# Softmax sums in one VectorE reduction, the second shift on GpSimd, and the scan's mask in a PSUM bank

### Which function is being tuned?

```python
scores = jnp.einsum('bhqd,bhkd->bhqk', q, k) / math.sqrt(dk)
sc = jax.nn.softmax(jnp.where(damb, scores, NEG), axis=-1)     # first softmax
sc = sc * smb * damb
distcum = jnp.cumsum(sc, axis=-1)
disttot = jnp.sum(sc, axis=-1, keepdims=True)
dist = jnp.sqrt(jnp.clip((disttot - distcum) * pos, 0.0, None))
te = jnp.clip(jnp.exp(dist * gamma), 1e-05, 100000.0)
scores = jnp.where(damb, jnp.where(smb, scores * te, NEG), NEG)
scores = jax.nn.softmax(scores, axis=-1)                       # second softmax
out = jnp.einsum('bhqk,bhkd->bhqd', scores, v)
```

### What was edited?

The three halving additions on GpSimd go; VectorE sums the 64 keys of each head directly. The second shift moves from VectorE to the end of GpSimd's step. The last exponential is written over its input in SBUF, not to a PSUM bank, and the logits read it from there. The freed bank holds the scan's mask as bytes, filled once at the start.

```diff
+        keep_ps = psK[:, 0:KEEP_COLS]
+        keep_at = keep_ps.bitcast(U8).rearrange("p (m k) -> p m k", m=2)
...
             def decays(i, layer, c, t):
...
-                after(act, logits_done, n)
-                nc.scalar.activation(psE[:], W[t][:], ACT.Exp, scale=-1.0).then_inc(te_done, 1)
+                nc.scalar.activation(W[t][:], W[t][:], ACT.Exp, scale=-1.0).then_inc(te_done, 1)
...
+            setup(nc.vector.tensor_copy(keep_bytes[:], keep[:]))
+            setup(nc.vector.tensor_copy(keep_ps, keep_bytes[:].rearrange("p m k -> p (m k)").bitcast(F32)))
...
             def scan(i, layer, c, t):
...
-                nc.vector.tensor_tensor_scan(W[t][:, ::-1], E[t][:, 1:H * S + 1][:, ::-1], keep[:, BMASK[layer]][:, ::-1],
+                nc.vector.tensor_tensor_scan(W[t][:, ::-1], E[t][:, 1:H * S + 1][:, ::-1], keep_at[:, BMASK[layer]][:, ::-1],
                                              0.0, ALU.add, ALU.mult).then_inc(scan_done, 1)
...
             def den1_of(i, layer, c, t):
-                dve.wait_ge(tree_step, over(tile_no(i, layer, c, t), 3))
-                nc.vector.tensor_reduce(den1[:, t], tree[2][:], AX_X, ALU.add).then_inc(den1_done, 1)
+                dve.wait_ge(exp1_done, tile_no(i, layer, c, t) + 1)
+                nc.vector.tensor_reduce(den1[:, t], per_head(E[t][:, 0:H * S]), AX_X, ALU.add).then_inc(den1_done, 1)
...
-                nc.vector.scalar_tensor_tensor(W[t][:], psE[:], TE_MIN, raw[t][:], ALU.max, ALU.mult).then_inc(logits_done, 1)
+                nc.vector.scalar_tensor_tensor(W[t][:], W[t][:], TE_MIN, raw[t][:], ALU.max, ALU.mult).then_inc(logits_done, 1)
...
-            def shift2(i, layer, c, t):
-                dve.wait_ge(max2_done, tile_no(i, layer, c, t) + 1)
-                nc.vector.tensor_tensor(per_head(W[t][:]), per_head(W[t][:]), over_keys(neg2[:, t]), ALU.add).then_inc(shift2_done, 1)
...
                 stage(i, r, 2, max2)
-                stage(i, r, 2, shift2)
...
+            def shift2(i, layer, c, t):
+                pool.wait_ge(max2_done, tile_no(i, layer, c, t) + 1)
+                nc.gpsimd.tensor_tensor(per_head(W[t][:]), per_head(W[t][:]), over_keys(neg2[:, t]), ALU.add).then_inc(shift2_done, 1)
...
             def step(i, r):
                 stage(i, r, 2, distances)
-                stage(i, r, 1, sums(0))
-                stage(i, r, 1, sums(1))
-                stage(i, r, 1, sums(2))
                 stage(i, r, 1, decayed)
+                stage(i, r, 2, shift2)
```

More of the change, by code:

```diff
@@ L23 @@
 BF16 = mybir.dt.bfloat16
+U8 = mybir.dt.uint8
 P = 128
@@ L34 @@
 VW = 2 * DK + 2
+KEEP_COLS = 2 * H * S // 4
 FC = DFF // P
@@ L195, in build @@
         psO = stack.enter_context(nc.psum_tensor("psO", [P, TOK], F32))
-        psE = stack.enter_context(nc.psum_tensor("psE", [P, TOK], F32))
+        psK = stack.enter_context(nc.psum_tensor("psK", [P, TOK], F32))
         psJ = [stack.enter_context(nc.psum_tensor(f"psJ{n}", [P, TOK], F32)) for n in range(JOB_BANKS)]
@@ L204, in build @@
         keep = sb("keep", [P, 2, H * S])
+        keep_bytes = sb("keep_bytes", [P, 2, H * S], U8)
         decay = sb("decay", [P, L, H * S])
@@ L226, in build @@
         PT = [sb(f"PT{n}", [P, HP, P]) for n in range(2)]
-        tree = [sb(f"tree{n}", [P, H, n]) for n in (32, 16, 8)]
         neg1 = sb("neg1", [P, TB, H])
@@ L276, in build @@
         raw_done = sem("raw_done")
-        tree_step = sem("tree_step")
         den1_done = sem("den1_done")
@@ L732, in _ @@
             dve.wait_ge(setup_pool, KEEP_DONE)
-            def over(n, k):
-                return n * 3 + k
+            setup(nc.vector.tensor_copy(keep_bytes[:], keep[:]))
+            setup(nc.vector.tensor_copy(keep_ps, keep_bytes[:].rearrange("p m k -> p (m k)").bitcast(F32)))
             def max1(i, layer, c, t):
@@ L745, in shift1 @@
                 dve.wait_ge(max1_done, n + 1)
-                after(dve, tree_step, over(n - TB, 1))
+                after(dve, den1_done, n + 1 - TB)
                 nc.vector.tensor_tensor(per_head(E[t][:, 0:H * S]), per_head(psS[t % 2][:]), over_keys(neg1[:, t]),
@@ L914, in _ @@
             pool.wait_ge(setup_dve, SETUP_DVE)
[L916 to L930, removed]
             def decayed(i, layer, c, t):
```

### Where does the old version spend its time?

One profiled execution on the slowest core, in us unless ns is written; L12 is line 12 of the kernel. 1 busy time (PEld: TensorE's weight loads), 2 busy tenths in 40 slices (PEclk: granted clock), 3 DMA queues, 4 the chain that ended last, 5 costly groups with the idle time before them and its releaser, 6 DMA issues.

```text
span 1267.3 us, 23594 instructions
## 1 busy us (share of the span) xinstructions
PE 1105.0 (87%) x6654; PEld 512.4 (40%) x6654; DVE 1100.3 (87%) x2041; ACT 1003.1 (79%) x1845; POOL 904.8 (71%) x993
## 2 busy tenths in 40 slices
PE   3677789999899989989898998989999998999866
PEld 3233344444444444444444444444443444444422
DVE  5676999989898998989899998989899898989561
ACT  2566888888888888888888888888887888888652
POOL 4655978877776877867777787777787687878260
PEclk8779999999999999999999999999999999999977
DMA  5000010100010000000000010001000001000000
GB/s 125 13 17 17 20 25 9 34 17 25 20 30 17 17 27 15 25 23 27 17 26 24 8 32 18 25 18 32 17 20 23 15 25 25 27 18 18 5 13 8
DMA packets 25112, 28.89 MB, mean 23 GB/s; under 512 B 10564, under 2 KB 12532, under 8 KB 25076
## 3 DMA queue, kind: packets, MB, share of 16 engines
q1 hardware_dynamic: 20424, 26.89, 7.9%
q10 hardware_dynamic: 4652, 1.57, 0.7%
HBM read 10.87 MB, written 4.98 MB: 13 GB/s over the span
## 4 chain that ended last, share of the span: by engine, by line
PE 31%; DVE 24%; issue 15%; ACT 14%; POOL 9%; DMA 4%; SPq 2%; DVEq 0%; POOLq 0%; ACTq 0%
POOL tree L928 7%; PE psJ L506 6%; DVE W L756 5%; PE psS L427 5%; DVE neg L777 4%; DVE W L773 4%; PE psJ L497 4%; ACT vx L627 3%; DMA xT<-in_x 3%; DVE E L748 3%; DVE neg L741 3%; PE psO L453 2%; PE psJ L470 2%; PE psT L382 2%; POOL W L943 2%
## 5 line engine op out<-in xcount | busy, mean ns | idle before, releaser
L928 POOL TENSOR_TENSOR tree<-tree 128x128 f32<-128x128 f32 (+1 forms) x384 | 306.6, 799 | 30.1
L936 POOL TENSOR_TENSOR W<-W,decay 128x512 f32<-128x512 f32 x192 | 243.8, 1270 | 75.1 <-DVE W L756 75.1
L756 DVE TENSOR_TENSOR_SCAN W<-E,keep 128x512 f32<-128x512 f32 x192 | 279.0, 1453 | 5.2 <-ACT E L578 5.2
L928 POOL TENSOR_TENSOR tree<-E 128x256 f32<-128x256 f32 x192 | 150.5, 784 | 157.9 <-ACT E L578 156.3
L943 POOL TENSOR_TENSOR W<-W,rden 128x512 f32<-128x512 f32 x192 | 200.1, 1042 | 50.2 <-DVE rden L766 47.1
L427 PE MATMUL psS<-kx,kh 128*64 128x512 f32 x768 | 214.6, 638 | 0.0
L578 ACT ACTIVATE E<-E 128x512 f32<-128x512 f32 x192 | 120.5, 628 | 68.2 <-DVE E L748 67.9
L589 ACT ACTIVATE W<-W,small 128x512 f32<-128x512 f32 x192 | 138.4, 721 | 38.1 <-POOL W L943 36.5
L382 PE MATMUL psT<-identf,W 128*128 128x128 f32 x768 | 124.9, 287 | 40.9 <-DVE W L781 40.9
L773 DVE SCALAR_TENSOR_TENSOR W<-psE,raw 128x512 f32<-128x512 f32 x192 | 130.7, 681 | 30.6 <-ACT psE L601 30.3
L453 PEld LDWEIGHTS psO<-vx,PT 128*64 128x64 f32 x3072 | 107.9, 140 | 112.7 <-issue 92.8
(11 more groups left out here) (105 smaller groups left out, 1630.6 us busy)
## 6 DMA issues: line engine op xcount, KB each, us to landing
kx<-kh SPq DMA_DIRECT2D x384, 32.0 KB, 1.9
xT<-in_ctx SPq DMA_DIRECT2D x16, 256.0 KB, 2.6
xT<-in_x SPq DMA_DIRECT2D x16, 256.0 KB, 2.6
out<-outT SPq DMA_DIRECT2D x16, 256.0 KB, 2.0
skew<-hidden ACTq DMA_DIRECT2D x1, 768.0 KB
hT<-skew ACTq DMA_DIRECT2D x2, 384.0 KB, 5.6
kx<-in_L_xattn_w SPq DMA_DIRECT2D x1, 512.0 KB, 4.2
w1T<-in_L_xattn_w SPq DMA_DIRECT2D x1, 512.0 KB, 5.7
```

The costliest lines, as they stand in the source:

```text
L756: nc.vector.tensor_tensor_scan(W[t][:, ::-1], E[t][:, 1:H * S + 1][:, ::-1], keep[:, BMASK[layer]][:, ::-1], 0.0, ALU.add, ALU.mult).then_ ...
L928: nc.gpsimd.tensor_tensor(tree[k][:], src[:, :, 0:half], src[:, :, half:2 * half], ALU.add).then_inc(tree_step, 1)
L936: nc.gpsimd.tensor_tensor(W[t][:], W[t][:], decay[:, layer], ALU.mult).then_inc(decay_done, 1)
```

### How long did it take before?

| | busy in the span | in 600 to 700 us |
|---|---|---|
| TensorE matmul | 1105.0 us (87%) | 91.14 us |
| VectorE | 1100.3 us (87%) | 92.11 us |
| ScalarE | 1003.1 us (79%) | 85.67 us |
| GpSimd | 904.8 us (71%) | 75.69 us |

### What was expected?

A loop through GpSimd, ScalarE and VectorE was to bound the kernel: 6.1 us plus 0.75 of ScalarE's jobs makes 6.85 us a step, 0.85 more, or 163 us over 192 steps. Predicted 1425 us, range 1350 to 1475.

### Did it help?

Run time went up by 14.5%.

The changed kernel took 1449.84 us, the median of four runs (1446.55 to 1451.18), against 1265.43 us before: a ratio of 1.145, 95% interval 1.143 to 1.147. It lies inside the range of the prediction, 25 us above its middle.

What follows compares the result with a forecast made beforehand.

Steps and rivals of the forecast that it cites:

- The loop: GpSimd's second shift waits for VectorE's second maximum; next tile's distances stand behind it and lead to the next maximum: 6.85 us.
- the bare loop: Logits and maximum 1.4 us, shift and distances 2.1, logarithm, root, raw copy and decay 2.5, hops 0.2: 6.1 us.
- the jobs: ScalarE's evictions, value copies and exponentials between root and decay, some norms before the root: about 9 us per 12 steps, 0.75 each.
- One eviction: On ScalarE, seven per 12 steps, each 0.69 us less about 0.1 us of overlap.
- One exponential of a norm: On ScalarE, four per 12 steps, each 0.63 us less about 0.1 us of overlap.
- Each copy of the values: On ScalarE, twelve per 12 steps, each 0.37 us less about 0.1 us of overlap.
- VectorE's saving: On VectorE, shift (0.75 us) and small sum (0.21) go, full sum (0.69) comes: 0.27 us less per step, 50 over 192.
- the loop had slack: Other side: unseen slack, for example shorter GpSimd operations, lets VectorE's 0.27 us per step count: 1215 us; faster 0.09.
- the ring: Same loop through GpSimd, ScalarE and VectorE, from one second shift to the next: 6.85 us per step with ScalarE's jobs.

### Why was the prediction right?

**The loop was there and it is the main cause.** The prediction read in the program that the second shift of a tile waits on GpSimd for the second maximum, that the next tile's distances stand behind it, and that these lead through logarithm, root and decay on ScalarE and the logits on VectorE to the next maximum. The trace of the changed kernel shows all three waits in it, GpSimd's for the maximum in each of 100 steps, 3.6 us a time. With the distances alone moved ahead of the shift in GpSimd's list, and everything else as changed, the kernel took 1262.97 us instead of 1449.84, or 0.995 of before instead of 1.145. So the order behind the shift cost the time: the shift's engine, its longer duration, the sum, the mask and the decay in place were the same in that run.

**The size of a turn was right, partly by luck in its terms.** The forecast was 6.85 us a step: 6.1 for the bare loop and 0.75 for the jobs that stand in it on ScalarE. Measured were 7.02, against 6.04 before (116 scans that start from 352.9 to 1047.0 us). Over 192 steps that is 188 us, and the kernel became 184 us slower.

The turns with different jobs in the changed kernel's timeline give each term. A turn with none takes 5.99 us, 0.11 less than forecast (shifts start at 404.08 and 410.07 us). One eviction adds 0.58 us, as forecast (0.69 less 0.1 of overlap). One exponential of a norm adds 0.37, where 0.53 was counted. Each copy of the values adds 0.40, where 0.27 was counted: the first three rows show a turn of 9.16 us with eight of them, which took 3.15 us with no overlap among them.

```profile
701.93 1.04 POOL L927 TENSOR_TENSOR W<-W,neg 128x512 f32<-128x512 f32 x1 [3.66 <-DVE neg L778]
...
705.76 3.15 ACT L630 COPY vx<-psJ 64x256 f32<-64x256 f32 x8
...
711.09 1.04 POOL L927 TENSOR_TENSOR W<-W,neg 128x512 f32<-128x512 f32 x1 [5.89 <-DVE neg L778]
...
714.93 0.63 ACT L604 ACTIVATE W<-W 128x512 f32<-128x512 f32 x1
...
716.59 0.68 DVE L774 SCALAR_TENSOR_TENSOR W<-W,raw 128x512 f32<-128x512 f32 x1
```

At these prices seven evictions, twelve copies and four exponentials in 12 steps make 10.3 us, or 0.86 us per step. The forecast's own terms add up to 9.5 us, which it rounded down to 9. The copies were its mis-sized term: overlap seen between other ScalarE operations (the copy of the raw scores starts 0.09 us before the end of the root) was carried to operations that do not show it. That 5.99 and 0.86 add up to the very 6.85 of the forecast is luck: the loop was put 0.11 us too long and the jobs 0.11 too short.

The rest of the 7.02 is a term that the forecast lacked. In some turns an engine is late by its own list: in the last two rows, in the turn after the eight copies, the decay ends at 715.56 us and the logits start at 716.59, since VectorE had been held up ahead of them. Over the 100 turns the logits started 0.10 us a turn later after the decay than in a bare turn, and the logarithm 0.05 us later after the distances.

**VectorE's saving was real and worth little.** The forecast counted 0.27 us less per step there, and gave 1215 us as the time if the loop had slack. The saving was even larger, since the scan went from 1.44 to 1.21 us, but in the ring it bought only waiting: the logits waited 117.9 us in 700 for ScalarE. And with the ring opened the kernel reached 1262.97 us, not 1215. The logits, now with both operands in SBUF, took 1.08 us on average there, which uses up 0.4 us per step of the saving. That alone does not explain it: with the last exponential back in PSUM and the mask back in SBUF they took 0.68 us again, and the time, 1258.82 us, could not be told from that run. What sets the pace there was not settled.

**What the other parts are worth depends on the shift's place.** With the shift moved alone, the three additions stood behind it as well and VectorE's small sum waited for them, and the shift took 1.61 us on average instead of 1.04: 1633.37 us. With the shift alone put back on VectorE it was 1346.64 us, with VectorE busy 95% and the logits at 1.11 us. Both were larger than expected, on the side that was expected.

### What carries over to other kernels?

When an operation moves to another engine, write down what stands behind it in that engine's order, and follow it: if the way leads back to what the operation waits for, that turn sets a floor to the time, however idle each engine looks. Ask how many steps one turn spans: here it had to fit into one step, and one line's place, which gave it two, was worth 187 us. Count the jobs that stand in the ring one by one, each at the price it has in place, and expect a job moved within an ordered list to hold up the ring somewhere else: with the decay moved ahead of ScalarE's jobs the kernel gained 52 us of the 150 or more that were expected.

### What did the runs show of the hardware?

Two operands of VectorE in SBUF and a GpSimd operation held each other up, and the PSUM bank decided which. With its mask in SBUF the scan took 1.21 us at least and 1.75 at most before the change; with the mask in PSUM it took 1.21 to 1.22. With the shift moved alone, the scan had a median of 1.215 us, and it was the shift beside it that mostly took longer: 1.885 to 1.889 us in the 59 cases where the scan had started first, 1.040 to 1.043 in the 22 where the shift had. The rows give the shortest, median and longest time in ns, of the scan before, of the scan in the changed kernel, and of the shift moved alone:

```profile
L756 DVE TENSOR_TENSOR_SCAN W<-E,keep x116: 1209/1476/1753, 352.9 to 1047.0; 128x512 f32<-128x512 f32 x116
```

```profile
L757 DVE TENSOR_TENSOR_SCAN W<-E,psK x100: 1207/1210/1222, 351.9 to 1049.8; 128x512 f32<-128x512 f32 x100
```

```profile
L942 POOL TENSOR_TENSOR W<-W,neg x89: 1040/1886/1889, 348.8 to 1048.8; 128x512 f32<-128x512 f32 x89
```

So the shorter scan was not a faster scan: it no longer waited, and the mask's bytes in PSUM cost nothing. The price came up at the logits, which had given up their operand in PSUM: 0.68 us with it, and up to 1.42 us without it beside GpSimd, with a median of 1.24 in the kernel with the distances moved ahead:

```profile
L774 DVE SCALAR_TENSOR_TENSOR W<-W,raw x117: 675/1236/1422, 351.5 to 1045.1; 128x512 f32<-128x512 f32 x117
```

In the changed kernel itself the same logits took 681 to 693 ns: none of the 100 met a GpSimd operation, since the ring left GpSimd idle just then.

The Trainium skill's page "GPSIMD Engine Reference", section "Specifications", says that GpSimd shares its SBUF interfaces with VectorE and meets contention from VectorE instructions with two SBUF inputs. The traces agree: the same GpSimd shift took 1.04 us alone and 1.89 us beside a scan with both inputs in SBUF, and 1.04 us beside one whose mask lay in PSUM. For the scan, whether the mask's place or its narrower type did it was not tried apart; the logits' operand was fp32 in both places, so there the place alone made the difference.
